# A two-stream expert layer whose experts are listed by index, with the first weights of both streams known ahead, and a state rounded on GpSimd

## The diff under test

The experts keep their own order; the counts of experts 0 and 7 are raised to at least one tile, so that P always begins with expert 0 and Q with expert 7. Their weights are loaded by plain DMAs: P's at the start of the FFN's block, Q's after the gathers of the first three row tiles. The buffers of P and Q change places (P's is now free during the statistics; the tables' scratch moves to the other). The ranking leaves the table chain. TensorE waits for the gate weights alone at the start. In the delta rule VectorE writes the f32 state once and GpSimd copies it to bf16.

```diff
-                ws = (wp_s, wq_s)
+                ws = (wq_s, res.bitcast(BF16))
...
-                a1h = wq_s.bitcast(F32)[:, 0:4096]
-                bv = wq_s.bitcast(F32)[:, 4096:4096 + 32 * 3 * NTI]
+                a1h = res[:, 0:4096]
+                bv = res[:, 4096:4096 + 32 * 3 * NTI]
...
+                        def first_w(st, e):
+                            for w in range(2):
+                                for q in range(2):
+                                    g.dma_start(out=ws[st][:, (2 * w + q) * 8192:(2 * w + q + 1) * 8192],
+                                                in_=(w1h_d, w2h_d)[w][q][128 * e:128 * e + 128, :]
+                                                ).then_inc(fs[wsem[st][w][q]], 16)
+
+                        first_w(0, 0)
...
-                        g.wait_ge(fs["r_w"], k + 1)
-                        if k == 0:
-                            g.wait_ge(fs["f_rs"], 16 * NT)
-                        g.wait_ge(fs["f_nm"], c16 + NT)
-                        for w in range(2):
-                            for q in range(2):
-                                load_w(0, 0, w, q)
                         g.wait_ge(fs["r_tab"], k + 1)
...
                         for s in range(3):
                             load_x(s)
-                        for w in range(2):
-                            for q in range(2):
-                                load_w(1, NP, w, q)
+                        g.wait_ge(fs["r_w"], k + 1)
+                        if k == 0:
+                            g.wait_ge(fs["f_rs"], 16 * NT)
+                        first_w(1, NE - 1)
...
+                        v.tensor_scalar(ne[:, 0:8:7], ne[:, 0:8:7], 1.0, None, ALU.max).then_inc(rv, 1)
...
-                        v.tensor_tensor(m8(g8), row(ne[:, 0:8]), colm(ne[:, 0:8]), ALU.is_gt).then_inc(rv, 1)
...
+                        v.tensor_tensor(m8(g8), row(ne[:, 0:8]), m8(kst[:, K_LT8:K_LT8 + 64]), ALU.mult).then_inc(rv, 1)
...
-                        pe.wait_ge(fs["f_b12"], 48 * (k + 1))
+                        pe.wait_ge(fs["f_wg"], 16 * (k + 1))
...
+                            if s + 1 < NS:
+                                zc(s + 1, a)
+
+                            g.wait_ge(cs["s_sb"], 2 * s + a + 1)
+                            g.tensor_copy(sbt[a][(s + 1) % 2], sf[a][:, :]).then_inc(cs["s_se"], 1)
...
                         if s > 0:
-                            v.wait_ge(cs["s_sb"], 2 * (s - 1) + a + 1)
-                        for out_, sg in ((sbt[a][(s + 1) % 2], cs["s_se"]), (sf[a][:, :], cs["s_sb"])):
-                            if s % 16 == 0:
-                                v.tensor_copy(out_, sb_ps[a][:, :]).then_inc(sg, 1)
-                            else:
-                                v.tensor_tensor(out_, sf[a][:, :], sb_ps[a][:, :], ALU.add).then_inc(sg, 1)
-                            v.wait_ge(cs["s_se"], 2 * s + a + 1)
+                            v.wait_ge(cs["s_se"], 2 * (s - 1) + a + 1)
+                        if s % 16 == 0:
+                            v.tensor_copy(sf[a][:, :], sb_ps[a][:, :]).then_inc(cs["s_sb"], 1)
+                        else:
+                            v.tensor_tensor(sf[a][:, :], sf[a][:, :], sb_ps[a][:, :], ALU.add).then_inc(cs["s_sb"], 1)
```

More of the change, by code:

```diff
@@ L33 @@
     SEQ += [(NP + _q, 1, _q), (NP - NQ + _q, 0, NP - NQ + _q)]
-NRV = 84
+NRV = 77
 NV_ISM = 17
-NV_SELT = 53
+NV_SELT = 46
 K_I128, K_I39, K_M16, K_LT8, K_LI, K_QM, K_QL, K_RST, K_TOK, K_END = 0, 128, 167, 183, 247, 286, 325, 364, 492, 524
@@ L211, in build_nc @@
             "f_kst", "f_rs", "f_xs0", "f_xs1", "f_xs2", "f_b12", "f_bn", "f_ag", "f_rv", "f_sd", "f_st", "f_nm", "f_tp", "f_te0", "f_te1",
-            "f_lg", "r_dv", "r_exp", "r_cum", "r_inv", "r_b1", "r_w", "r_tab", "r_tab2", "w1P0", "w1P1", "w2P0", "w2P1",
+            "f_lg", "r_dv", "r_exp", "r_pe", "f_wg", "r_w", "r_tab", "r_tab2", "w1P0", "w1P1", "w2P0", "w2P1",
             "w1Q0", "w1Q1", "w2Q0", "w2Q1", "xg0", "xg1", "xg2", "e_xt", "e_xv0", "e_xv1", "e_h", "e_hd",
@@ L220, in emit_ffn @@
                 wq_s = sb("wq_s", (128, 32768), BF16)
-                wp_s = res.bitcast(BF16)
-                ws = (wp_s, wq_s)
+                ws = (wq_s, res.bitcast(BF16))
                 kst = sb("kst_s", (128, K_END), F32)
@@ L244, in emit_ffn @@
                 e88 = sb("e88", (128, 128), F32)
-                f88 = sb("f88", (128, 128), F32)
                 ne = sb("ne", (128, 64), F32)
@@ L292, in _ @@
                         g.dma_start(out=wg_s.rearrange("p (c e) -> p c e", c=8),
-                                    in_=wg_d.rearrange("(c p) e -> p c e", p=128)).then_inc(fs["f_b12"], 16)
+                                    in_=wg_d.rearrange("(c p) e -> p c e", p=128)).then_inc(fs["f_wg"], 16)
                         g.dma_start(out=b1all[:, :], in_=b1_d).then_inc(fs["f_b12"], 16)
                         g.dma_start(out=b2all[:, :], in_=b2_d).then_inc(fs["f_b12"], 16)
+                        def first_w(st, e):
[5 more added lines that the diff above has]
+                        first_w(0, 0)
                         g.reg_mov(bc_x, T - 1)
@@ L440, in _ @@
                         et = lambda ap: ap.rearrange("p (e t) -> p e t", t=NT)
-                        v.wait_ge(fs["r_cum"], k + 1)
+                        v.wait_ge(fs["r_pe"], 3 * k + 1)
                         v.tensor_copy(et(totc[:, :]), pb[4][:, 128:256].rearrange("p (t e) -> p e t", e=NE)
@@ L455, in _ @@
                         v.wait_ge(rv, next(nr))
+                        v.tensor_scalar(ne[:, 0:8:7], ne[:, 0:8:7], 1.0, None, ALU.max).then_inc(rv, 1)
+                        v.wait_ge(rv, next(nr))
                         row = lambda ap: ap.unsqueeze(1).to_broadcast([128, NE, NE])
-                        colm = lambda ap: ap.unsqueeze(2).to_broadcast([128, NE, NE])
                         m8 = lambda ap: ap.rearrange("p (a b) -> p a b", b=NE)
-                        g8, h8 = e88[:, 0:64], f88[:, 0:64]
@@ L460, in _ @@
-                        v.tensor_tensor(m8(g8), row(ne[:, 0:8]), colm(ne[:, 0:8]), ALU.is_gt).then_inc(rv, 1)
-                        v.tensor_tensor(m8(h8), row(ne[:, 0:8]), colm(ne[:, 0:8]), ALU.is_equal).then_inc(rv, 1)
+                        g8 = e88[:, 0:64]
+                        v.tensor_tensor(m8(g8), row(ne[:, 0:8]), m8(kst[:, K_LT8:K_LT8 + 64]), ALU.mult).then_inc(rv, 1)
                         v.tensor_reduce(ne[:, 40:41], ne[:, 0:8], AX.X, ALU.add).then_inc(rv, 1)
-                        next(nr), next(nr)
@@ L464, in _ @@
-                        v.wait_ge(rv, next(nr))
-                        v.tensor_tensor(h8, h8, kst[:, K_LT8:K_LT8 + 64], ALU.mult).then_inc(rv, 1)
-                        v.tensor_scalar(ne[:, 41:42], ne[:, 40:41], float(NP + 1), None, ALU.add).then_inc(rv, 1)
                         next(nr)
                         v.wait_ge(rv, next(nr))
-                        v.tensor_tensor(g8, g8, h8, ALU.add).then_inc(rv, 1)
+                        v.tensor_reduce(ne[:, 24:32], m8(g8), AX.X, ALU.add).then_inc(rv, 1)
@@ L470, in _ @@
+                        v.tensor_scalar(ne[:, 41:42], ne[:, 40:41], float(NP + 1), None, ALU.add).then_inc(rv, 1)
                         v.scalar_tensor_tensor(st39[:, 0:39], kst[:, K_QM:K_QM + NTI], ne[:, 40:41],
                                                kst[:, K_LI:K_LI + NTI], ALU.mult, ALU.add).then_inc(rv, 1)
-                        next(nr)
-                        v.wait_ge(rv, next(nr))
-                        v.tensor_reduce(ne[:, 8:16], m8(g8), AX.X, ALU.add).then_inc(rv, 1)
@@ L475, in _ @@
[L475 to L481, removed]
@@ L482, in _ @@
-                        v.tensor_tensor(m8(g8), m8(g8), row(ne[:, 0:8]), ALU.mult).then_inc(rv, 1)
-                        v.wait_ge(rv, next(nr))
-                        v.tensor_reduce(ne[:, 24:32], m8(g8), AX.X, ALU.add).then_inc(rv, 1)
+                        next(nr), next(nr)
                         v.wait_ge(rv, next(nr))
@@ L589, in _ @@
                         assert next(nr) == NRV * (k + 1) + 1
-                        v.wait_ge(fs["r_b1"], k + 1)
+                        v.wait_ge(fs["r_pe"], 3 * k + 2)
                         v.tensor_copy(b1t[:, 0:312], pb[0][:, 0:312])
                         v.tensor_copy(b1t[:, 312:624], pb[1][:, 0:312])
-                        v.wait_ge(fs["r_inv"], k + 1)
+                        v.wait_ge(fs["r_pe"], 3 * k + 3)
                         v.tensor_scalar(ptab[:, NTI:2 * NTI], pb[3][:, 2 * NTI:3 * NTI], -BIG, BIG, ALU.mult,
@@ L694, in _ @@
                         pe.matmul(pb[4][:, 128:256], ones_bf[:, :], ism[:, :], start=True,
-                                  stop=True).then_inc(fs["r_cum"], 1)
+                                  stop=True).then_inc(fs["r_pe"], 1)
                         pe.wait_ge(rv, NRV * k + NV_SELT)
+                        pe.wait_ge(fs["f_b12"], 32 * (k + 1))
                         for fb in range(16):
@@ L699, in _ @@
```

(19 more changed lines are left out.)

## What the kernel has to compute

```python
x = L0_attn_a_x                                   # (8, 2048, 1024)
x = x + _L0_attn_a_ref(_layernorm(x), ...)        # one head: softmax over an axis of size 1
x = x + _L0_ffn_ref(_layernorm(x), Wg, W1, b1, W2, b2)
x = x + _L0_attn_b_ref(_layernorm(x), ...)        # delta rule with a recurrent state, and an EMA
x = x + _L0_ffn_ref(_layernorm(x), Wg, W1, b1, W2, b2)

def _L0_ffn_ref(x, Wg, W1, b1, W2, b2):           # 8 experts, 2 per token
    probs = jax.nn.softmax(xm @ Wg, axis=-1)
    topk_p, topk_i = jax.lax.top_k(probs, 2)
    ...
    for e in range(8):
        h = jax.nn.relu(xs @ W1[e] + b1[e])       # 1024 -> 2048
        ye = h @ W2[e] + b2[e]                    # 2048 -> 1024
        ...                                       # rows of expert e, times topk_p, added to their tokens

def step(S, inp):                                 # in the delta rule, per head
    q_i, k_i, u_i, w_i = inp
    u_new = u_i - w_i @ S
    ...
    S = S + jnp.einsum('bhck,bhcv->bhkv', k_i, u_new)
```

## Baseline

| | |
|---|---|
| median of 3 runs | 2553.7 us (2551.83 to 2555.85) |
| profiled execution | 2550.82 us |
| span of its slowest core (core 3) | 2549.3 us |
| spans of cores 0 to 3 | 2547.7, 2534.5, 2527.3, 2549.3 us |
| spans of cores 4 to 7 | 2473.5, 2486.9, 2490.3, 2488.7 us |
| TensorE busy, slowest core | 1899.4 us (75%) |
| VectorE, ScalarE, GpSimd busy | 847.3, 631.1, 666.9 us |
| software DMA queue | 130.47 MB |

### Profiler output for the unedited kernel

One profiled execution on the slowest core, in us unless ns is written; L12 is line 12 of the kernel. 1 busy time (PEld: TensorE's weight loads), 2 busy tenths in 40 slices (PEclk: granted clock), 3 DMA queues, 4 the chain that ended last, 5 costly groups with the idle time before them and its releaser, 6 DMA issues. The chain is left out here.

```text
span 2549.3 us, 48223 instructions; the slowest of 8 cores (2473.5 to 2549.3 us)
## 1 busy us (share of the span) xinstructions
PE 1899.4 (75%) x18574; PEld 1299.8 (51%) x18574; DVE 847.3 (33%) x2205; ACT 631.1 (25%) x1357; POOL 666.9 (26%) x733
## 2 busy tenths in 40 slices
PE   6542599999968921999766566663249999996798
PEld 6442477667645711444533455322236666664565
DVE  4560122222111222247467666535312222221121
ACT  0130122222211212444233244515002222221121
POOL 0002244444333320122020233000114444442242
PEclk9756799999989965999988688885579999999899
DMA  8269532332593132124110100255783333329711
GB/s 200 74 168 174 95 54 51 52 58 51 89 195 50 22 86 75 22 39 82 23 17 1 34 2 2 88 183 198 129 156 51 48 53 55 53 44 150 147 26 26
DMA packets 125581, 199.10 MB, mean 78 GB/s; under 512 B 75790, under 2 KB 88462, under 8 KB 121248
## 3 DMA queue, kind: packets, MB, share of 16 engines
q0 software_dynamic: 81392, 130.47, 30.8%
q1 hardware_dynamic: 43968, 65.56, 8.1%
HBM read 1391.84 MB, written 69.21 MB: 573 GB/s over the span
## 5 line engine op out<-in xcount | busy, mean ns | idle before, releaser
L728 PE MATMUL pb<-Dxt,res 128*128 128x128 bf16 x2816 | 166.7, 221 | 39.8 <-DMA res<-w1h,Dwidx 32.0
L1304 PE MATMUL pb<-CxT,Cwst 128*128 128x512 bf16 x768 | 195.7, 401 | 0.0
L728 PE MATMUL pb<-Bxt,res 128*128 128x128 bf16 x2816 | 165.6, 222 | 37.1 <-DMA res<-w1h,Bwidx 35.3
L728 PEld LDWEIGHTS pb<-Dxt,res 128*128 128x128 bf16 x2816 | 162.2, 99 | 47.9 <-issue 43.2
L728 PEld LDWEIGHTS pb<-Bxt,res 128*128 128x128 bf16 x2816 | 163.2, 99 | 43.1 <-issue 38.4
L751 PE MATMUL pb<-res,DhT 128*128 128x512 bf16 x704 | 164.7, 394 | 27.0 <-DMA res<-w2h,Dwidx 27.0
L751 PE MATMUL pb<-res,BhT 128*128 128x512 bf16 x704 | 163.4, 392 | 27.9 <-DMA res<-w2h,Bwidx 27.9
L609 DVE TENSOR_SCALAR DhT<-pb,Db1t 128x128 bf16<-128x128 f32 x312 | 87.8, 344 | 249.5 <-PE pb L728 249.5
L609 DVE TENSOR_SCALAR BhT<-pb,Bb1t 128x128 bf16<-128x128 f32 x312 | 87.8, 344 | 241.5 <-PE pb L728 234.5
L656 ACT ACTIVATE DhT<-pb,Db1t 128x128 bf16<-128x128 f32 x312 | 88.9, 369 | 274.9 <-PE pb L728 267.0
L656 ACT ACTIVATE BhT<-pb,Bb1t 128x128 bf16<-128x128 f32 x312 | 88.9, 369 | 252.0 <-PE pb L728 228.7
(11 more groups left out here) (408 smaller groups left out, 3146.8 us busy)
## 6 DMA issues: line engine op xcount, KB each, us to landing
res<-x SPq DMA_DIRECT2D x16, 512.0 KB, 13.6
res_d<-res SPq DMA_DIRECT2D x16, 512.0 KB, 5.8
Cnae<-res_d SPq DMA_DIRECT2D x16, 512.0 KB, 3.2
res<-res_d SPq DMA_DIRECT2D x16, 512.0 KB, 4.4
out<-res SPq DMA_DIRECT2D x16, 512.0 KB, 5.2
res<-out SPq DMA_DIRECT2D x16, 512.0 KB, 5.7
xg_d<-Bxl SPq DMA_DIRECT2D x16, 256.0 KB, 5.2
xg_d<-Dxl SPq DMA_DIRECT2D x16, 256.0 KB, 2.0
```

The source lines that it names most:

```text
L728: ins = pe.matmul(pb[fb // 4][:, (fb % 4) * 128:(fb % 4 + 1) * 128], w[:, o:o + 128], xT[:, c * 128:(c + 1) * 128], start=(c == 0), stop=( ...
L1304: ins = pe.matmul(pb[i % 2][:, :], wst[:, o:o + 128], xT[:, c * 2048 + tb * 512:c * 2048 + (tb + 1) * 512], start=(c == 0), stop=(c == 7))
```

## Expected

TensorE was taken to bound both FFNs, apart from waits around the first tile and changes of expert. 2553.7 + 45 - 15, less some for cores whose expert 0 has several tiles, gave 2572 us, range 2495 to 2612.

## On the chip

New time over old: 1.0492, so slower.

The changed kernel takes 2682.19 us (median of 4 runs, 2667.0 to 2686.3), against 2553.7 us before: the ratio is 1.0492, 95% interval 1.0437 to 1.0546. By the ratio it is slower by about 126 us, above the top of the predicted range. Every core got slower, from 29 us (core 7) to 137 us (core 0, now the slowest).

A forecast was written before the change was run, and what follows sets the result against it.

The forecast's parts named there:

- +40 us on the second FFN: Second FFN, core whose expert 0 is empty or short: later tables and extra weight changes, about +40 us in sum.
- +5 us on the first: First FFN, core whose expert 0 is empty or short: the same sum, put at +5 us.
- 15 us for Q's change: Each FFN: one more late change of weights, for expert 7, costs 15 us.
- The early load: Statistics: first weights' load meets the residual's reads; tables 30 us later in second FFN, 10 to 15 us in first.
- the two waits: Second FFN after the tables: 35.8 us for gathered rows, 38.9 us for the first weights' second half; change targets these 75 us.
- the rival that the prediction held strongest: FFNs: expert 0 fills five or more tiles on slow cores, both first waits vanish, near 2480 us; faster had chance 0.38.
- the second tile's result: FFN where P runs alone, short expert 0: second tile ends some 110 us after the tables, about where it ended before.
- The state loop: Delta rule: VectorE sheds 0.69 of 2.1 us per head and step, GpSimd takes the copy; counted as -15 us.

## Review

### Why the prediction was wrong

(P and Q are the two streams of tiles, P from the front of the list of experts and Q from its end; P runs alone for the first five tiles. The tables, which VectorE builds before each FFN's tiles, say which expert and which rows each tile has.) The direction was right and the size was not: 18 us slower were forecast and about 126 measured. The main cause of the loss is in two parts. The order of the experts took 99 us by itself (2547.3 to 2646.4 us), most of it where short lists in front make P change its weights while it runs alone. The load of the first weights during the statistics took 85 to 92 us: with that load held back until the statistics were over, and the rest of the change kept, the kernel took 2587.4 us beside the same 2547.3, a ratio of 1.0132 instead of 1.0492.

The two terms of the sum that failed are these. For a core whose expert 0 is short the prediction put +40 us on the second FFN and +5 us on the first, for later tables and for one early change of weights in P and one in Q. On core 0, the slowest, the second FFN's stages took 103.7 us more and the first's 54.0 us more. The +5 does not follow from the prediction's own terms either: 10 to 15 us of later tables and 15 us for Q's change, less seven table operations of 0.5 us, make more than 20.

**The early load was mis-sized.** The prediction put the delay of the tables at 30 us in the second FFN and 10 to 15 us in the first; on core 0 it was 45.9 and 51.7 us, on all cores 42 to 52. That is about the whole time in which the 8.4 MB come in by themselves (50 us with the load held back), as if the statistics had stood still for it. They nearly did: before, the residual's tiles came in while the engines moved over 350 GB/s; during the load the engines were as busy (share 1.0), moved about 200 GB/s, and VectorE got a tile every 11 to 15 us. A tile is 0.52 MB, so the residual had some 35 to 50 of those 200 GB/s. The prediction gave no working for its 30 us. In the second FFN's 50 us the trace counts 487 packets of 8 KB or more, which are the weights, and 626 of 2 to 8 KB, which are the residual: nearly as many of either kind, so the stream of large packets got most of the bytes. Turns by packet would explain this; no run varied the packets' size. The first FFN reads no residual there, and the prediction priced it lower; but its normalized tiles go out through three buffers, each store stands in the sync engine's queue behind a 512 KB copy of the residual, and that queue moved 1.15 MB in 50 us during the load, where it had moved 9.45 MB in 30 us before. ScalarE waited 51.1 us for the stores instead of 5.1. The Trainium skill says that DMAs started from different engines run on the same 16 DMA engines and interleave ("DMA: Bandwidth & Descriptors", section "Issuing engines are not separate DMA queues"). The trace agrees: while GpSimd's load ran, the sync engine's reads took 32.6 us from issue to landing (the median in those 50 us), against 5.9 us on this core before.

**One of the two waits was misread.** The prediction counted two waits after the tables, 35.8 us for the first gathered rows and 38.9 us for the second half of the first weights, and said that the change goes for both. The trace before, looked at tile by tile, says otherwise (core 3, second FFN; GpSimd's issue of the load, then TensorE around the wait):

```profile
1860.45 0.99 POOL L300 DMA_INDIRECT res<-w1h,Dwidx  x1 [5.58 <-PE pb L728]
...
1864.18 7.08 PE L751 MATMUL pb<-res,DhT 128*128 128x512 bf16 x32
1899.49 8.61 PE L728 MATMUL pb<-Dxt,res 128*128 128x128 bf16 x128 [28.23 <-DMA res<-w1h,Dwidx]
```

The load is issued at 1860.45 us, after the first tile's first products, and the first tile's last products end before the wait begins. It is the second tile that waits, 26.6 us on core 0 and 28.2 us on core 3, for a load of its own that is skipped and stands in the queue behind Q's first weights (on core 3 the last of their packets ends at 1898.1 us). The change leaves those weights ahead of it, so the wait stayed: 24.5 us on core 7, whose expert 0 is long, and 50.4 us on core 0, where a real load follows. With Q's weights issued later, the second tile's wait fell to 5.7 us on core 0, but the third tile waited 37.2 us and the kernel took 2678.5 us. Only the first wait, for the rows, went: from 35.8 us on core 3 before to 2.2 us on core 0 after. (That the rows go ahead of Q's weights was nothing new: on core 3 before, their gathers were issued from 1816.1 us, Q's weights from 1819.9 us.) With the second wait still there, the rival that the prediction held strongest falls as well (a long expert 0 on the slow cores, both waits gone, 2480 us). Core 7 has the long expert 0 that was to make it much faster, and went from 2488.7 to 2517.7 us: it won 30 and 28 us to the first tile's result, and lost 50 and 42 us in the statistics.

**The order was seen, and undercounted.** That a short expert 0 forces a change in the part where P runs alone was right. So was its time: the second tile's result was forecast some 110 us after the tables, and came 109 us after them on core 0 in the second FFN. But before it came after 101 us, not at the same time, and the tables themselves came later. The prediction then counted one early change in P and one in Q. On core 0 P changes a second time among its first five tiles, which makes a step of 15 us into one of 50 (with the order alone). No row that the prediction read told which cores have two short lists in front. The 15 us for Q's change were about right (12 to 15 us).

**The state loop was right.** 15 us were forecast. With GpSimd's copy alone the kernel got 23 us faster (2547.3 to 2524.2 us), and in the changed kernel the stretch between the FFNs lost 18 us on core 0. The price was too high: GpSimd's copy of 128x512 takes 611 ns, not four times the 0.37 us that the prediction read for a quarter of the columns, and hardly more than the 604 ns of the first of GpSimd's two 128x128 products there. The Trainium skill says of GpSimd's elementwise work that "1-input is roughly line-rate" ("GPSIMD Engine Reference", section "Engine selection"). Here VectorE's own pass over as many elements, an addition with two inputs, took 688 ns, so the trace does not speak against it.

A rest stays open. In the second FFN of core 0 the profiled execution after the change takes 15.6 us for each undisturbed tile, the kernel with the order alone 15.1, at a granted clock of 1.00 in both. Over 38 tiles that is some 20 us of the 92 us by which that stretch grew. It is no work of the change alone: core 3 had 15.7 us there before it, and 15.1 us in its first FFN (the prediction took 15.7 for both), and with Q's weights later core 0 had 15.1 us.

### What to carry to other kernels

A load that is moved to an earlier time is free only where the DMA engines are idle then; look at their busy share in that very stretch, and hold the load until the transfers on the critical path are done. An order of work that looks arbitrary (largest first) may be what hides the loads of all the others: before it is simplified, ask which piece will now stand first, and what its shortness lets show. A wait named after a load may be for whatever stands ahead of that load in its queue, even where the load itself moves nothing: find out which piece of work waits before counting the wait as won.

### What was not expected of the hardware

A skipped indirect load (all rows out of bounds) still ends only after the transfers issued before it: TensorE waited 24.5 to 37.2 us for nothing moved, and on core 3 before it went on 1.4 us after the last packet ahead of the skipped load had ended. The Trainium skill has descriptors start in order within one queue of one engine, but does not promise that an earlier one has finished writing when a later one completes ("DMA: Bandwidth & Descriptors", section "Two DMAs through the same engine are not ordered"). The runs agree with the order; in each of these waits the earlier load had also landed.

By itself, the load of weights from f32 to bf16 fills the DMA engines (share 1.03) at 172 GB/s as the trace counts it (core 0 with the load held back, 1800 to 1810 us), where the residual's reads and the stores reach 354 and 381 GB/s at shares of 1.16 and 1.00. The trace counts what is written: 2048 KB for 128x8192 elements is two bytes each, while the kernel's source is f32. Counted as read, 172 GB/s are 344, so the engines were hardly slower; a load that casts just looks half as large as it is.

GpSimd's copy of 512 columns (611 ns) costs as much as its first product of 128 columns (604 ns).
